# Four half-width loads of x in a fused layer norm, attention and FFN block

## What was changed

Each tile of x is loaded as two halves of 256 columns, so SyncE issues four loads of 128 KB in place of two of 256 KB, each with a semaphore of its own. `bn_stats` runs once for each half when that half is there, and `bn_aggr` combines the two sets of statistics of a tile. `COL_HALVES` is `(slice(0, E // 2), slice(E // 2, E))`. The counts of the steps of the layer norm follow.

```diff
-        stats = sb("stats", [P, TILES, 6])
+        stats = sb("stats", [P, TILES, 2, 6])
...
-        x_in = [sem(f"x_in{t}") for t in range(TILES)]
+        x_in = [[sem(f"x_in{t}{h}") for h in range(2)] for t in range(TILES)]
...
             for t in range(TILES):
-                sp.dma_start(acc[:, t], x_tiles[t]).then_inc(x_in[t], 16)
+                for h, cols in enumerate(COL_HALVES):
+                    sp.dma_start(acc[:, t, cols], x_tiles[t][:, cols]).then_inc(x_in[t][h], 16)
...
-                dve.wait_ge(x_in[0], 16)
-                nc.vector.bn_stats(stats[:, 0], acc[:, 0]).then_inc(ln_ops, 1)
+                for h, cols in enumerate(COL_HALVES):
+                    dve.wait_ge(x_in[0][h], 16)
+                    nc.vector.bn_stats(stats[:, 0, h], acc[:, 0, cols]).then_inc(ln_ops, 1)
                 behind("stats0")
-                nc.vector.bn_aggr(mean_var[:, 0], stats[:, 0]).then_inc(ln_ops, 1)
+                nc.vector.bn_aggr(mean_var[:, 0], stats[:, 0].rearrange("p h s -> p (h s)")).then_inc(ln_ops, 1)
...
-                dve.wait_ge(x_in[1], 16)
-                nc.vector.bn_stats(stats[:, 1], acc[:, 1]).then_inc(ln_ops, 1)
+                for h, cols in enumerate(COL_HALVES):
+                    dve.wait_ge(x_in[1][h], 16)
+                    nc.vector.bn_stats(stats[:, 1, h], acc[:, 1, cols]).then_inc(ln_ops, 1)
                 behind("stats1")
-                nc.vector.bn_aggr(mean_var[:, 1], stats[:, 1]).then_inc(ln_ops, 1)
+                nc.vector.bn_aggr(mean_var[:, 1], stats[:, 1].rearrange("p h s -> p (h s)")).then_inc(ln_ops, 1)
```

More of the change, by code:

```diff
@@ L48, in fused_block @@
     EXP_STEP = 8
-    LN_STEPS = ["stats0", "moments0", "less_mean0", "stats1", "moments1", "half", "guess", "square", "newton", "rstd"]
+    LN_STEPS = ["stats0a", "stats0", "moments0", "less_mean0", "stats1a", "stats1", "moments1", "half", "guess", "square", "newton", "rstd"]
     VALUES_READ = 10
```

## The program it belongs to

```python
xn = _layernorm(x, axis=-1)                       # x: [2, 1024, 512] f32
q = einsum('bse,edh->bsdh', xn, Wq) + bq          # D = 16, 32 heads
k = einsum('bse,edh->bsdh', xn, Wk) + bk          # 8 heads, each repeated 4 times
v = einsum('bse,edh->bsdh', xn, Wv) + bv
scores = einsum('bsdh,bseh->bsde', q, k) / sqrt(D)
attn = softmax(scores, axis=-1)
att = einsum('bsde,bseh->bsdh', attn, v)
g = linear_dsv3(xn, w1, w1_scale)                 # 512 -> 1792, weights with one scale per 128x128
u = linear_dsv3(xn, w3, w3_scale)
y = linear_dsv3(silu(g) * u, w2, w2_scale)        # 1792 -> 512
return x + att + y
```

## Baseline

| what | value |
|---|---|
| device time, median of 3 runs | 82.39 us |
| the three runs | 79.77, 82.39, 85.04 us |
| profiled execution: span of the slowest core | 76.5 us |
| profiled execution: its own device time | not listed apart from the three |
| spans of the 8 cores | 76.1 to 76.5 us |
| granted TensorE clock, by core | 0.995 to 1.000 |
| busy share: TensorE, VectorE, ScalarE, GpSimd | 93%, 86%, 68%, 73% |
| chain that ended last: TensorE, DMA, VectorE | 79%, 8%, 5% of the span |
| loads of x: number, size, median to landing | 2, 256 KB, 3.3 us |

### Its profile

How to read it: one execution, slowest core, us unless ns; L and a number is a source line. 1 busy time by engine, 2 the same in 40 slices (tenths; PEclk the granted TensorE clock), 3 DMA queues, 4 the chain that set the end, 5 groups by cost and what they waited for, 6 DMA issues and landing times.

```text
span 76.5 us, 1372 instructions; the slowest of 8 cores (76.1 to 76.5 us)
## 1 busy us (share of the span) xinstructions
PE 70.8 (93%) x469; PEld 63.8 (83%) x469; DVE 66.1 (86%) x98; ACT 52.0 (68%) x111; POOL 56.1 (73%) x38
## 2 busy tenths in 40 slices
PE   0996899999999999999999999999999999999950
PEld 0361699999998999899999989899999989898840
DVE  5098999994699599999999999699999999997660
ACT  0835884989438717959698695999964979992000
POOL 1000836999998797798896969789499999999000
PEclk9999999999999999999999999999999999999999
DMA  0998999989999999999999730000000000000034
GB/s 13 243 174 221 345 297 312 367 300 334 322 353 341 360 355 348 317 312 364 332 325 195 225 132 0 0 0 0 9 0 0 0 0 0 0 0 0 9 121 153
DMA packets 5232, 13.72 MB, mean 179 GB/s; under 512 B 613, under 2 KB 874, under 8 KB 5098
## 3 DMA queue, kind: packets, MB, share of 16 engines
q1 hardware_dynamic: 5184, 13.63, 56.8%
q10 hardware_dynamic: 42, 0.01, 0.1%
HBM read 13.12 MB, written 0.52 MB: 178 GB/s over the span
## 4 chain that ended last, share of the span: by engine, by line
PE 79%; DMA 8%; DVE 5%; POOL 2%; SPq 2%; issue 0%
PE ps_u L260 24%; PE ps_y L306 24%; PE ps_g L260 23%; DMA w_raw<-w_all 8%; PE ps_kv L244 3%; PE ps_g L244 3%; POOL gu_lo L514 2%; DVE xT_lo L586 2%; DVE gu_lo L579 1%; SPq L186 1%; PE ps_scale L306 1%; PE ps_kv L306 1%; DVE gu_hi L570 1%; DVE w_raw L593 1%; DVE acc L760 1%; SPq L187 1%
## 5 line engine op out<-in xcount | busy, mean ns | idle before, releaser
L487 POOL TENSOR_TENSOR gu_lo<-w_raw,gu_hi 128x1024 fp32r<-128x1024 f32 x10 | 24.6, 2459 | 1.2 <-DVE wqkv_lo L627 0.6
L492 POOL TENSOR_TENSOR dn_lo<-w_raw,dn_hi 128x512 fp32r<-128x512 f32 x14 | 19.3, 1382 | 4.3 <-ACT dn_hi L412 4.2
L395 ACT CAST gu_hi<-w_raw 128x1024 fp32r<-128x1024 f32 x10 | 10.5, 1047 | 4.3 <-DVE w_raw L599 4.3
L599 DVE TENSOR_TENSOR w_raw<-w_raw,ps_scale 128x1024 f32<-128x1024 f32 x10 | 12.1, 1214 | 0.0
L402 ACT ACTIVATE w_raw<-w_raw,scale 128x128 f32<-128x128 f32 x36 | 11.6, 399 | 0.0
L306 PE MATMUL ps_y<-dn_hi,h_hi 128*128 128x512 f32 x26 | 10.3, 395 | 0.0
L306 PE MATMUL ps_y<-dn_hi,h_lo 128*128 128x512 f32 x26 | 10.3, 395 | 0.0
L306 PE MATMUL ps_y<-dn_lo,h_hi 128*128 128x512 f32 x26 | 10.1, 389 | 0.0
L260 PEld LDWEIGHTS ps_g<-xT_hi,gu_hi 128*128 128x128 f32 x56 | 8.4, 189 | 1.5 <-DVE gu_hi L570 0.5
L260 PE MATMUL ps_g<-xT_hi,gu_hi 128*128 128x256 f32 x56 | 9.2, 286 | 0.3 <-ACT xT_hi L381 0.3
L260 PE MATMUL ps_g<-xT_hi,gu_lo 128*128 128x256 f32 x56 | 9.1, 285 | 0.1
(11 more groups left out here) (108 smaller groups left out, 132.6 us busy)
## 6 DMA issues: line engine op xcount, KB each, us to landing
w_raw<-w_all SPq DMA_DIRECT2D x13, 512.0 KB, 15.1
w_raw<-w_all SPq DMA_DIRECT2D x16, 256.0 KB, 15.2
wq_raw<-wq SPq DMA_DIRECT2D x1, 1024.0 KB, 13.0
acc<-x SPq DMA_DIRECT2D x2, 256.0 KB, 3.3
wkv<-wkv_all SPq DMA_DIRECT2D x1, 512.0 KB, 11.2
out<-acc SPq DMA_DIRECT2D x1, 256.0 KB, 2.3
out<-acc SPq DMA_DIRECT2D x2, 128.0 KB, 2.0
touched<-w_all ACTq DMA_DIRECT2D x1, 1.0 KB, 2.5
```

The lines of the kernel that those rows point to most:

```text
L395: nc.scalar.copy(gu_hi[:, n % GU_RING], w_raw[:, n, GATE:UP + 1]).then_inc(gu_hi_done, 1)
L487: nc.gpsimd.tensor_tensor(gu_lo[:, n % GU_RING], w_raw[:, n, GATE:UP + 1], gu_hi[:, n % GU_RING].bitcast(F32), ALU.subtract).then_inc(gu_l ...
L492: nc.gpsimd.tensor_tensor(dn_lo[:, n % DN_RING], w_raw[:, n, DOWN], dn_hi[:, n % DN_RING].bitcast(F32), ALU.subtract).then_inc(dn_lo_done, 1)
L599: nc.vector.tensor_tensor(w, w, scale_operand(scale_ps[:, n], 0, 2 * KB), ALU.mult).then_inc(gu_scaled, 1)
```

## Timing with the edit

Change in run time: +2.8%.

| | before | changed |
|---|---|---|
| device time, median | 82.17 us (79.77 to 85.04, 4 runs) | 81.66 us (81.21 to 82.39, 4 runs) |
| ratio changed to before | | 1.0275, 95% interval 1.0163 to 1.0386 |
| profiled execution: span of the slowest core, its device time | 76.5 us, not listed | 79.4 us, 81.21 us |
| spans of the 8 cores | 76.1 to 76.5 us | 78.1 to 79.4 us |
| mean granted TensorE clock, by core | 0.995 to 1.000 | 0.972 to 1.000 |

The medians can't be compared with each other, since some runs of the kernel before were disturbed; the ratio leaves those out. The changed kernel is slower, by nearly 3% in both; the intervals reach from 1.6 to 3.9%, so whether it's more than 2% isn't settled.

A forecast was written before the change was run, and what follows sets the result against it. Block 0's up matrix was taken to bound the start, with TensorE busy to the end behind it. Nothing gained and 0.86 us lost on that matrix gave 82.39 + 0.86 = 83.2 us, 1.0% slower, range 80.8 to 85.2 us.

The forecast's parts named there:

- within 2%: The outcome of a time within 2% of the kernel before, given a chance of 0.67.
- The step that the up matrix of block 0 bounds the start: Kernel start: up matrix lands at 8.51 us, VectorE's scaling starts 0.02 us behind; its delay reaches the end nearly whole.
- The gain of at most 0.35 us a tile: Statistics of x: half the first bn_stats (0.69 us) runs before the tile is whole; 0.19 us or nothing shows at the end.
- The cost of 0.86 us for two added issues: SyncE, ahead of every weight load: block 0's gate and up loads go out 0.86 us later; some may vanish in the queue.
- The stronger loss that was named: DMA queue paced by loads, not bytes: up matrix 2.3 us later, end at 84.7 us; slower by over 2% had chance 0.28.
- The 1.15 us between two landings: The second x load landed 1.15 us behind the first though issued 0.43 us behind; taken as the queue's pace per load.
- 0.19 us between two chains: Kernel start: VectorE idle 0.19 us before the up matrix came, taken as all the slack the statistics chain has.

## Review

### Why the prediction was right in its range and wrong in its path

The main cause of the slower end is that the last of x comes 1.5 to 2 us later when it is split into four loads (6.1 to 6.6 us on the median core, instead of 4.6). This moves the transposes back, by 1.4 us on the median core of the first chip, and it makes TensorE's idle time ahead of them longer: a median of 2.0 us over the 16 cores traced on two chips (1.4 to 2.9), instead of 0.8 us (none to 1.9). Behind the longer idle time 14 of these 16 cores did their first products at the length of the 1.2 GHz level for several us, and one of 16 in the kernel before. On the second chip, with the loads split and nothing else changed, the kernel took 1.0359 times the time before (1.0296 to 1.0422); the whole change took 1.028 (1.0188 to 1.0373), and with eight filler products in the idle time, x as late as ever, 1.010 (1.0064 to 1.0136). So of 2.3 us (0.028 times 82.0) about 1.5 us go with the clock, and 0.8 us are left for the late x and the fillers themselves. That is the device time, which the slowest core sets; on the median core the clock's part is less, 1.1 us between the first transpose and the first down product on the second chip, 0.8 us on the first.

- **Time and range.** 83.2 us, 1.0% slower, was forecast as the likeliest case, with a range of 80.8 to 85.2 us. The measured median of 81.66 us lies within it, but the range was the spread of the times before, so that says nothing for the path. The ratio of 1.0275 (1.0163 to 1.0386) is nearly three times the forecast loss, and "within 2%" had been given the best chance.
- **The step that the up matrix of block 0 bounds the start.** This step failed. It was read from the slowest core alone, where VectorE had waited 0.19 us for the up matrix. On four of the eight cores of the kernel before the chain of waits already ran through the load of x. In the changed kernel both scalings of block 0 ran back to back with no wait for weights on six of eight cores.
- **The gain of at most 0.35 us a tile, and no loss on the side of x.** This failed most. It took for granted that the last part of x lands no later than before. Tile 0 did gain: its `bn_aggr` began at 4.21 instead of 4.57 us on the median core. But tile 1's, on which the scale of both tiles waits, began at 7.01 instead of 5.64 us. The halves also cost a little work: two `bn_stats` of 256 columns took 0.75 us where one of 512 took 0.69.
- **The cost of 0.86 us for two added issues.** The issues did cost about that: 1.80 us for four, 0.86 for two. But it was put on the weights, which mostly had time. The same 0.94 us falls on the last load of x, which goes out at 2.2 instead of 1.2 us, and this the prediction left out. The 1.4 us by which the transposes began later came from x.
- **The stronger loss that was named** was a queue paced by loads rather than by bytes, 2.3 us and an end at 84.7 us. Its size, 2.8% of 82.39 us, was met by luck: a large part of the measured loss is the clock. Half of its reason holds: four loads of whole 2 KB rows made x late (ratio 1.0414, 1.0357 to 1.0472). But two loads of 1 KB rows did so as well (1.0333, 1.0266 to 1.0400), so it is the length of the rows too; and it was put on the weights, not on x. The 1.15 us between two landings that it was reckoned from was the widest of the eight cores; on the others they lie 0.4 to 0.9 us apart.
- **What was left out** was the clock. TensorE's idle time was in the trace before, and there all cores had the fast products behind it, even one that had been idle for 1.74 us; that a longer one could be paid for twice wasn't thought of.

The chain of waits of one core, with 0.19 us between two chains, says little of which one a change will lengthen. Here a look at the other seven cores would have shown that x was the tighter one on half of them.

### What to carry to other kernels

Splitting a first load so that work can begin on a part of it pays only if the last part lands no later: look at when the last piece is issued and lands, not the first, and at what the pieces behind it on the queue do. Where the matrix engine stands idle at the start, reckon a delay twice: once as time, and once as the clock that it may lose or not yet have; a few products on data that nobody needs gave much of it back here (the ratio to the kernel before fell from 1.028 to 1.010). And read a wait on all cores before a sum is built on it.

### What the runs showed of the hardware

- On the chip of the experiments two loads of 256 KB were all there at 4.6 us on the median core; the same bytes in two loads of 1 KB rows at 5.4 us, in four loads of 2 KB rows at 6.2 us, in four of 1 KB rows at 6.3 us. In the trace of the changed kernel's slowest core little moves for 1.6 us while two of the four loads haven't landed; its reason stays open.
- The Trainium skill, DMA: Bandwidth & Descriptors, section "Why small descriptors are slow (HBM only)", puts a fixed overhead of about 3 cycles on each packet; worked out from its 32 bytes a cycle, an estimate, that is 35 cycles for a packet of 1 KB instead of 32, under a tenth. The 0.8 us by which two loads of short rows were later than two of long ones, on 3.35 us to landing, is more than this overhead would make, and the measurement decides.
- The clock isn't the same for equal idle times. Of two cores of the changed kernel idle for 1.46 and 1.53 us in one execution, one then did four products in 0.64 us and the other in 1.06; in the kernel before a core idle for 1.88 us did its first four products in 0.90 us, and one idle for 0.77 us took 1.55. What decides it isn't shown.
- The granted clock of the profile read 1.00 on every core at the start of the kernel, where seven products of 512 columns took 3.17 us, though eight of them took 1.89 us later on. It read 1.00 all the while on cores whose products stayed long until about 15 us, and 0.50 where they had been short before. At the start the length of the products shows the level, and the row doesn't.
- On the chip of the experiments all kernels, the one before too, were granted 0.81 from 17 to 21 us until about 47 us, with all eight cores at work. The Trainium skill, TensorE: Matmul & The Clock Gate, section "Why this matters for your kernels", says to expect 13/16 of the clock with three or more cores of a die busy; this chip agrees (13/16 is 0.8125); the chip of the first times didn't show it in the profiled executions (1.00 in the same stretch on all cores), and the measurement decides.
